# Joined row maxima by difference products, and the values of a key tile in two pieces

### What is the reference?

```python
q = (x @ Wq + bq).reshape(B, S, H, Dh)          # S = 1024, H = 16, Dh = 16
latent = x @ Wl + bl
k = (latent @ Wk + bk).reshape(B, S, H, Dh)
v = (latent @ Wv + bv).reshape(B, S, H, Dh)
scores = jnp.einsum('bihd,bjhd->bhij', q, k) * SCALE
attn = jax.nn.softmax(scores, axis=-1)
out = jnp.einsum('bhij,bjhd->bihd', attn, v).reshape(B, S, D)
out = out @ Wo + bo
```

### Which lines change?

The maximum of two row products S0 (first 512 keys) and S1 (last 512 keys) is also the maximum over S0 + relu(S1 - S0). In eleven joined sets of four products (four in unit 0, one in each later unit) TensorE accumulates S1 - S0 in one bank, with keys negated once by GpSimd; ScalarE takes its relu into SBUF; TensorE makes S0; and one VectorE instruction adds the two and reduces the sum to its maximum. A set so has six row matmuls, two ScalarE passes and two VectorE passes. GpSimd now casts the down weights. The value products of a key tile, but for the first and the last of a unit, are made in two pieces of 256 queries, one ahead of the fourth column product and one behind the burst. The core of the diff:

```diff
-WD_AT = (2, 5) + tuple(BURSTS * e + 4 for e in range(1, EXPERTS - 1))
+FIRST_ROWS = MAX_TILES // 4
+JOINED = tuple(range(2 * FIRST_ROWS, MAX_TILES, 4)) + tuple(MAX_TILES * u + 18 for u in range(1, UNITS))
+DIFFERENCE = {q + k: 2 * j + k for j, q in enumerate(JOINED) for k in range(2)}
+SUM_OF = {q + 2 + k: 2 * j + k for j, q in enumerate(JOINED) for k in range(2)}
+LEAD_DIFFERENCES = sum(n < MAX_TILES for n in DIFFERENCE)
+LEAST = -3.4028234e38
...
-EARLY_ROWS = (2, 6, 10)
-FIRST_ROWS = MAX_TILES // IB
+EARLY_ROWS = (2, 6, 8)
...
+        excess = [w2[k][:].bitcast(F32).rearrange("p (s f) n -> p s (f n)", s=2)[:, s] for k in range(2)
+                  for s in range(2)]
+
+        ks_negated = [w1[g // 2][:].rearrange("p c (h n) -> p c h n", h=PH)[:, g % 2] for g in range(GROUPS)]
...
+            for first in (n - 3, n - 2, n - 1, n):
+                if first in JOINED:
+                    p, jb = first % MAX_TILES // IB + (n - first) % 2, 0
+                    break
+            else:
+                if u == 0:
+                    jb, p = divmod(r, FIRST_ROWS)
+                else:
+                    p, jb = divmod(r, IB)
...
+        def reduced_by(n):
+
+            return sum(k not in DIFFERENCE for k in range(n + 1))
+
+        def wait_for_all_rows(pe):
+            pe.wait_ge(rows_max_done, reduced_by(UNITS * MAX_TILES - 1))
+            pe.wait_ge(excess_done, len(DIFFERENCE))
+
+        row_bank, row_before, last_in, in_ring = {}, {}, {}, 0
         for n in range(UNITS * MAX_TILES):
-            row_before[n], last_in[row_bank_of(n)] = last_in.get(row_bank_of(n)), n
+            if n in DIFFERENCE and n < MAX_TILES:
+                b = COL_BANK[DIFFERENCE[n] % len(COL_BANK)]
+            else:
+                b = ROW_BANK[in_ring % len(ROW_BANK)]
+                in_ring += 1
+            row_bank[n], row_before[n], last_in[b] = b, last_in.get(b), n
...
+            def negate_keys(g):
+
+                pool.wait_ge(k_loaded[g] if g else first_k_loaded, STACK_LOADED)
+                pool.tensor_scalar(ks_negated[g], ks[:, g, :, 0:NB], -1.0, 1.0, ALU.mult, ALU.mult)\
+                    .then_inc(k_negated, 1)
+
+            def down_weights(split):
+                pool.wait_ge(split.loaded, split.loaded_at)
+                pool.tensor_copy(split.parts[0], split.staged).then_inc(split.hi_done, 1)
                 lo_parts(split)
+
+            for e in range(2):
+                down_weights(split_d[e])
+            for g in range(GROUPS):
+                negate_keys(g)
+            for e in range(2, EXPERTS):
+                down_weights(split_d[e])
...
+            def excess_of(n):
+
+                k = DIFFERENCE[n]
+                if k >= len(excess):
+                    act.wait_ge(rows_max_done, reduced_by({j: m for m, j in SUM_OF.items()}[k - len(excess)]))
+                act.wait_ge(rows_full, n + 1)
+                act.activation(excess[k % len(excess)], bank[row_bank[n]][:], ACT.Relu).then_inc(excess_done, 1)
...
-                if n in WD_AT:
-                    hi_part(split_d[WD_AT.index(n)])
                 if r == BURSTS - 2 and u + 1 < UNITS:
                     maxima_to_rows(u + 1)
                 for hh in range(GH):
...
                         act.wait_ge(av_done, n - 1)
                     act.activation(probs[:, tile % P_SLOTS, :], col_bank((exp_done, tile + 1))[:], ACT.Exp,
                                    scale=SCALE).then_inc(exp_done, 1)
+                    if n and hh % 2 and AHEAD + GH * (n + 1) in JOINED:
+                        excess_of(AHEAD + GH * (n + 1) + hh // 2)
...
+            def row_product(n, keys, first, last):
+                u, hh, it, jb = row_of(n)
+                g, ib = divmod(u, IB)
+                rows, it = half_rows(hh), it + HT * ib
+                return pe.matmul(bank[row_bank[n]][:], qs[rows, g, hh % PH, it * P:(it + 1) * P],
+                                 keys[rows, hh % PH], start=first, stop=last)
+
+            def row_tile(n):
+
+                wait_for_row(n)
+                g, jb = n // MAX_TILES // IB, row_of(n)[3]
+                row_product(n, ks[:, g, :, jb * NB:(jb + 1) * NB], True, True).then_inc(rows_full, 1)
+
+            def difference(n, part):
+
+                g = n // MAX_TILES // IB
+                if part == 0:
+                    wait_for_row(n)
+                    row_product(n, ks[:, g, :, NB:TOKENS], True, False)
                 else:
-                    pe.wait_ge(*((q1_lo_done, 2) if n < 2 else (v1_done, 2)))
-
-                rows = half_rows(hh)
-                pe.matmul(bank[row_bank_of(n)][:], qs[rows, g, hh % PH, it * P:(it + 1) * P],
-                          ks[rows, g, hh % PH, jb * NB:(jb + 1) * NB],
-                          start=True, stop=True).then_inc(rows_full, 1)
+                    row_product(n, ks_negated[g], False, True).then_inc(rows_full, 1)
...
-            def values(n):
+            def values(n, part):
 
                 u, jt = divmod(n, BURSTS)
                 g, ib = divmod(u, IB)
+                if jt in (0, TT - 1):
+
+                    if part == 0:
+                        return
+                    queries = slice(0, NB)
+                else:
+                    queries = slice(part * NB // 2, (part + 1) * NB // 2)
                 if jt == 0 and u:
                     pe.wait_ge(o_done, u)
                 pe.wait_ge(exp_done, (n + 1) * GH)
                 for hh in range(GH):
-                    last = pe.matmul(bank[OUT_BANK][32 * hh:32 * hh + 32, :], v_aug[:, jt, GH * g + hh, :],
-                                     probs[:, (n * GH + hh) % P_SLOTS, :], start=(jt == 0),
+                    last = pe.matmul(bank[OUT_BANK][32 * hh:32 * hh + 32, queries], v_aug[:, jt, GH * g + hh, :],
+                                     probs[:, (n * GH + hh) % P_SLOTS, queries], start=(jt == 0),
                                      stop=(jt == TT - 1))
-                last.then_inc(av_done, 1)
+                if part:
+                    last.then_inc(av_done, 1)
...
-            for n in range(EARLY_ROWS[2], AHEAD):
-                if n == FIRST_ROWS:
-
-                    pe.wait_ge(q1_lo_done, 4)
-                    pe.wait_ge(v1_done, 4)
-                    pe.wait_ge(v_ones_done, 1)
+            for n in range(EARLY_ROWS[2], 2 * FIRST_ROWS):
+                row_tile(n)
+            for n in range(2 * FIRST_ROWS, MAX_TILES, 4):
+                for part in range(2):
+                    for k in range(2):
+                        difference(n + k, part)
+                for k in range(2, 4):
+                    row_tile(n + k)
+            for n in range(MAX_TILES, AHEAD):
                 row_tile(n)
                 if n == MAX_TILES + 5:
+                    pe.wait_ge(excess_done, LEAD_DIFFERENCES)
                     maxima(0)
+            pe.wait_ge(v_ones_done, 1)
             row = AHEAD
             for n in range(UNITS * BURSTS):
                 u, r = divmod(n, BURSTS)
...
                     pe.wait_ge(m_loaded, 32 * (u + 1))
                 if r == BURSTS - 2 and u + 1 < UNITS:
                     maxima(u + 1)
+                joined = row in JOINED
                 for hh in range(GH):
                     column_tile(n, hh)
-                    if row < UNITS * MAX_TILES:
+                    if joined:
+                        difference(row + hh // 2, hh % 2)
+                    elif row < UNITS * MAX_TILES:
                         row_tile(row)
                         row += 1
+                    if n and hh == GH - 2:
+                        values(n - 1, 0)
+                if joined:
+                    for k in range(2, 4):
+                        row_tile(row + k)
+                    row += 4
                 if n < CATCH_UP:
                     for _ in range(GH):
                         row_tile(row)
                         row += 1
                 if n:
-                    values(n - 1)
+                    values(n - 1, 1)
                 if n in EARLY_OUT:
 
                     tp = EARLY_OUT.index(n)
                     if tp == 0:
                         pe.wait_ge(split_o.done, 1)
                         pe.wait_ge(att1_done, EVEN_TURNED)
-                        pe.wait_ge(rows_max_done, UNITS * MAX_TILES)
+                        wait_for_all_rows(pe)
                     for t in range(2):
                         out_attention(tp, t)
                 if n == ROUTER_BURST:
                     transposes(NORM_ROUTER, 0, n_router)
-            values(UNITS * BURSTS - 1)
+            for part in range(2):
+                values(UNITS * BURSTS - 1, part)
...
+                if n in DIFFERENCE:
+                    return
                 dve.wait_ge(rows_full, n + 1)
+                if n in SUM_OF:
+
+                    more = excess[SUM_OF[n] % len(excess)]
+                    dve.wait_ge(excess_done, SUM_OF[n] + 1)
```

(59 more changed lines are left out.)

### Where does the old version spend its time?

The page is one execution under the profiler, slowest core; times in us unless marked ns, Lnnn a source line. Parts: engine busy times, 40 slices in busy tenths (PEclk is TensorE's granted clock), DMA queues, the critical chain, the costliest instruction groups (busy, mean ns, idle before and its releaser), DMA issues.

```text
span 490.6 us, 6925 instructions; the slowest of 8 cores (484.9 to 490.6 us)
## 1 busy us (share of the span) xinstructions
PE 420.1 (86%) x2588; PEld 197.7 (40%) x2588; DVE 345.9 (71%) x675; ACT 264.7 (54%) x470; POOL 154.6 (32%) x156
## 2 busy tenths in 40 slices
PE   1696789967577897989899898898888999999997
PEld 1356638446333211212122122123254665566656
DVE  5853657547686898999999999986475873344435
ACT  2674174536354205888988988997824423322240
POOL 2997728980414000100000000054032223222330
PEclk9998979979558755999999999999999999999999
DMA  7993000001001243000000000000000000000002
GB/s 207 261 273 82 0 1 2 0 0 44 1 0 33 53 99 75 2 25 23 1 24 3 23 24 0 24 2 2 1 0 1 1 0 1 0 3 1 0 1 86
DMA packets 16595, 16.92 MB, mean 34 GB/s; under 512 B 2865, under 2 KB 15026, under 8 KB 16562
## 3 DMA queue, kind: packets, MB, share of 16 engines
q1 hardware_dynamic: 16394, 16.37, 12.3%
q10 hardware_dynamic: 168, 0.11, 0.1%
HBM read 12.16 MB, written 1.05 MB: 27 GB/s over the span
## 4 chain that ended last, share of the span: by engine, by line
DVE 37%; PE 35%; ACT 7%; DMA 6%; POOL 5%; SPq 4%; issue 4%; ACTq 0%; DVEq 0%; POOLq 0%
DVE row_max L1653 26%; PE bank L1059 25%; DMA q_stack<-in_L_ffn_Wu_dram 4%; ACT r L1001 4%; SPq L565 3%; DVE r L1450 2%; PE bank L1307 2%; DVE r L1571 2%; PE bank L1295 1%; PE bank L1233 1%; PE bank L1317 1%; POOL k_stack L767 1%; PE bank L1073 1%; POOL rstd L727 1%; POOL x_tok L762 1%
## 5 line engine op out<-in xcount | busy, mean ns | idle before, releaser
L1653 DVE TENSOR_REDUCE row_max<-bank 128x1 f32<-128x512 f32 x256 | 154.7, 680 | 3.8 <-PE bank L1233 3.8
L1001 ACT ACTIVATE r<-bank 128x512 f32<-128x512 f32 x256 | 131.3, 606 | 18.6 <-PE bank L1295 18.5
L1233 PE MATMUL bank<-k_stack,q_stack 64*128 64x512 f16 x256 | 89.4, 421 | 4.7 <-issue 2.4
L1295 PE MATMUL bank<-q_stack,k_stack 64*128 64x512 f16 x256 | 75.4, 389 | 16.5 <-ACT r L1001 7.2
L1307 PE MATMUL bank<-r 128*32 128x512 f32 x512 | 69.1, 612 | 2.3 <-ACT r L1001 1.3
L820 POOL TENSOR_TENSOR r<-r 128x512 f16<-128x512 f32 x32 | 37.5, 1174 | 77.3 <-ACT r L1021 77.3
L1014 ACT ACTIVATE r<-bank 128x512 f32<-128x512 f32 x32 | 19.0, 597 | 75.7 <-PE bank L1059 75.6
L1295 PEld LDWEIGHTS bank<-q_stack,k_stack 64*128 64x128 f16 x256 | 18.1, 94 | 92.9 <-ACT r L1001 74.9
L1722 DVE TENSOR_TENSOR r<-r,bank 128x512 f32<-128x512 f32 x32 | 21.8, 685 | 44.8 <-PE bank L1059 43.5
L1059 PE MATMUL bank<-xT,wg_hi 128*128 128x512 f16 x128 | 43.3, 379 | 1.4 <-DVE xT L1470 1.1
L1059 PE MATMUL bank<-xT,wu_hi 128*128 128x512 f16 x128 | 43.3, 379 | 0.0
(11 more groups left out here) (224 smaller groups left out, 706.3 us busy)
## 6 DMA issues: line engine op xcount, KB each, us to landing
k_stack<-in_L_ffn_Wg_dram SPq DMA_DIRECT2D x1, 2048.0 KB, 12.6
q_stack<-in_L_ffn_Wu_dram SPq DMA_DIRECT2D x1, 2048.0 KB, 21.4
q_stack<-r SPq DMA_DIRECT2D x18, 64.0 KB, 2.3
k_stack<-r SPq DMA_DIRECT2D x18, 64.0 KB, 2.2
x_tok<-in_L_attn_x_dram SPq DMA_DIRECT2D x4, 256.0 KB, 4.1
wd_hi<-in_L_attn_w_dram SPq DMA_DIRECT2D x1, 1024.0 KB, 10.8
wd_lo<-in_L_attn_w_dram SPq DMA_DIRECT2D x1, 1024.0 KB, 13.4
r<-in_L_ffn_Wd_dram SPq DMA_DIRECT2D x4, 256.0 KB, 2.8
```

The lines of the kernel that those rows point to most:

```text
L1001: act.activation(probs[:, tile % P_SLOTS, :], col_bank((exp_done, tile + 1))[:], ACT.Exp, scale=SCALE).then_inc(exp_done, 1)
L1233: pe.matmul(bank[row_bank_of(n)][:], qs[rows, g, hh % PH, it * P:(it + 1) * P], ks[rows, g, hh % PH, jb * NB:(jb + 1) * NB], start=True, s ...
L1295: pe.matmul(col_bank((exp_done, tile + 1))[:], ks[rows, g, hh % PH, jt * P:(jt + 1) * P], qs[rows, g, hh % PH, ib * NB:(ib + 1) * NB], sta ...
L1653: dve.tensor_reduce(row_max[:, u % 2, it, hh, jb:jb + 1], bank[row_bank_of(n)][:], AX_X, ALU.max)\
```

### What were the times without the change?

| what | value |
|---|---|
| median of 3 runs | 494.08 us |
| the 3 runs | 492.57, 494.08 and 512.67 us |
| profiled execution, its own time | 492.37 us |
| its span on the slowest core | 490.6 us (cores: 484.9 to 490.6) |
| TensorE matmul busy | 420.1 us (86%) |
| VectorE busy | 345.9 us (71%) |
| ScalarE busy | 264.7 us (54%) |
| GpSimd busy | 154.6 us (32%) |
| row-maximum reductions, L1653 | 154.7 us in 256 instructions |
| share of them in the chain that ended last | 26% |
| exponentials, L1001 | 131.3 us in 256 instructions |

### What happened to the run time?

Slower: a run takes 0.64% more time than it did.

The change made the kernel slower by a little: in time the ratio of after to before is 1.0064 (95% interval 1.0032 to 1.0095), which from the 494.61 us of before in these comparisons is about 497.8 us. The raw median of the seven runs after, 515.1 us, counts runs in which some cores had a lower clock and isn't used; the profiled execution (515.1 us) had cores 6 and 7 at such a clock, so all lines of after are read from its core 4, whose span is 488.8 us.

The account below looks back on a forecast made before the run. The prediction took VectorE to bound the second attention stage. Savings of 2.5 us in unit 0 and 4.5 us in units 1 to 7 summed to 7 us, giving 487 us, with a range of 478 to 497 us.

Parts of the forecast that it names:

- VectorE set the pace: Second attention stage: VectorE is the limit, 32 row-maximum reductions taking 19.31 us of each unit's 19.87 us, without idle time.
- ScalarE's added passes are covered by its slack and by the weight casts that leave it: Joined sets: ScalarE's added passes of the differences were claimed to be covered, with no time charged for them.
- The 4.5 us forecast for units 1 to 7: Seven sets there: at most 8.4 us saved on VectorE, of which some 4.5 us left after TensorE's part.
- 0.65 was assumed: Joined sets: a two-operand VectorE pass priced at 0.65 us, so a set saves about two passes, 1.2 us.
- The 2.5 us forecast for unit 0: Four sets in unit 0: could save 4.8 us, counted as 2.5 us because TensorE is busy at the 1.2 GHz level.
- forecast at up to 1.46 us a burst: Two value pieces on TensorE: sixteen shorter load and matmul pairs at 91 ns, 1.46 us, making the burst 2.54 us.
- the strongest way to the other side: Load-bound value pieces: TensorE sets the pace at about 2.7 us a burst, kernel near 504 us; slower by over 2%: 0.12.

### Why was the prediction wrong?

The prediction was 487 us, 7 us faster, in a range of 478 to 497 us; the kernel came out at about 497.8 us, 3.2 us slower.

The main cause: the joined sets of units 1 to 7 put two more passes on ScalarE, which had no room for them. With those seven sets taken out and the rest of the change kept, the kernel ran in 490.3 us, 0.9901 of before (0.9872 to 0.9930), and a unit took 19.78 us (19.87 before) where the changed kernel needs 20.91. Each set saved VectorE two passes of 0.60 us, and made it stand 2.12 us for ScalarE's relu.

**The limit of the stage.** The forecast said that VectorE set the pace. It did, busy 29.79 of 30 us, and this part was right. What it missed is that ScalarE was level with it. A burst on VectorE is 4 x 0.60 = 2.4 us. On ScalarE it is four exponentials in 2.06 us and a wait of 0.33 us, 2.39 us, and that wait doesn't come from VectorE: a column product waits for the burst's first exponential to free a bank, the values follow it, then the next column product, for which ScalarE waits. The value pieces loosen this loop a little (in a plain burst after the change the fourth column product follows the first piece without a wait, at 213.03 us), which fits the longer period with whole values. The gain of relieving one engine ends at the other.

**The step that failed** is the sentence that ScalarE's added passes are covered by its slack and by the weight casts that leave it. The slack was read as an average: busy 26.96 of 30 us leaves 3 us in 12 bursts. The two relu passes come in one burst and take 2 x 0.48 = 0.96 us there: ScalarE then worked without a gap from 201.59 to 211.62 us, and VectorE stood in that time. That the idle thirds of a microsecond of the other bursts can't be gathered for them is read from the kernel and not tested: at most three column products (three banks) can lie ready for ScalarE, and at most four row products for VectorE. Cutting two of the burst's exponentials to 8 of 512 queries showed that the period pays for what is added there: from the first of two exponentials to the relu behind them was now 0.54 us where it had been 0.95, twice in the burst, so ScalarE had 0.82 us less to do; the period fell by 0.83, from 20.91 to 20.08 us, and the kernel to 492.1 us. That is still 0.30 us over a unit without a set (19.78), and VectorE stood 0.94 and 0.35 us. The added work that was left, 0.96 less 0.82, is 0.14 us of it; the rest stays open. Leaving out one of the two products of each difference, with ScalarE's work kept, left the period at 20.91 us on four of six cores (two cores had two longer ones of 22.2 us first), and so the two added products themselves cost nothing there. The casts had stood in the fifth burst of a unit and the sets stand in the second, so they freed nothing where the relu passes are; and without sets in the units the period was 19.78 us both with them on ScalarE (the kernel before with value pieces) and with them on GpSimd (sets in unit 0 alone).

**Time or place.** About half of the loss is the place of the relu passes in ScalarE's order: made ahead of the exponentials instead of behind, with the same work, the period was 20.43 us and the kernel level with before (0.9981, 0.9960 to 1.0003). VectorE still waited 0.93 and 0.71 us, more than the 1.2 us saved. The first of these waits ended with TensorE's sum product, which stands in its order behind the fourth column product, and that one had waited 0.45 us for an exponential to free its bank: ScalarE's delay reaches VectorE by the banks as well. The second was the relu's again: its difference was ready at 233.02 us, and it started at 233.90, behind two exponentials. Whether the set would pay with the sum products further ahead in TensorE's order, or the second relu further ahead in ScalarE's, was not tried. Two bursts later in the unit, away from the output copy, the set cost nearly the same: 20.74 us a unit, 1.0063 in time.

**The 4.5 us forecast for units 1 to 7** became a loss of 6.0 us (141.2 to 147.3 us for seven periods). VectorE's side of it was priced well: an add-and-reduce pass is 0.69 us long where 0.65 was assumed, and the next starts 0.6 us after it.

**The 2.5 us forecast for unit 0** were 3.8 us: from the first row reduction to the first unit's maximum 22.1 us before and 18.3 us after. There ScalarE has nothing else to do, and six products of a set, at a granted clock of 0.50 over 166 to 171 us (the 1.2 GHz level), take TensorE 1.4 us, little more than VectorE's two passes of 0.61 us. TensorE's timeline on core 4 of the changed kernel shows two sets 1.41 us apart (166.40 and 167.81), each of two products with negated keys among four others:

```profile
166.40 0.98 PE L1295 MATMUL bank<-w_hi,q_stack 64*128 64x512 f16 x2
166.83 1.56 PE L1295 MATMUL bank<-k_stack,q_stack 64*128 64x512 f16 x4
167.81 1.00 PE L1295 MATMUL bank<-w_hi,q_stack 64*128 64x512 f16 x2
```

**The value pieces** were forecast at up to 1.46 us a burst; in the strongest way to the other side they made TensorE's whole burst 2.7 us. They took 1.14 us, against 0.99 whole, and a plain burst of TensorE, its waits included, 2.39 us (212.46 to 214.85). Alone they changed nothing (1.0015, 0.9990 to 1.0040), and beside the sets they helped: with whole values the steady period was 21.24 us against 20.91, though the kernel's time (1.0070, 1.0044 to 1.0097) can't be told from the changed kernel's. The kernel did end slower, but not in the way that was named for it.

### What carries over to other kernels?

Before work is moved off the engine that sets the pace, write the cycle of the next one out from its timeline and follow its waits back. A wait that leads to the engine being relieved is slack; one that comes round to the helper itself, through banks and another engine's order, is not. Here 2.06 us of work and 0.33 us of such a wait were a full cycle of 2.39 us, though the busy share says 90%. Slack that lies in small pieces was not there for two added passes in one burst; a stage in which the helper stands idle, like unit 0 here, is where such a trade pays (the kernel with only those four sets was 1% faster). And in a shared in-order engine put the pass that others wait for ahead of those that nobody waits for yet: that order alone was worth 0.48 us a unit.

### What did the runs show of the hardware?

- Two row or column products on 64 rows each run side by side when they use different halves of the array: at 206.22 us a row and a column product start together, and in the sets of unit 0 (granted clock 0.50) six products of 0.59 to 0.62 us each by their mean finish in 1.4 us. The Trainium skill, "TensorE: Matmul & The Clock Gate", Part 3 on packing small matmuls, says that with a tile position for each instruction multiple matmuls run concurrently in the same array; the trace agrees. It fits this that leaving out one of the two products of each difference changed nothing in a unit's period: 20.91 us with and without it.
- ScalarE starts its next pass on a 128x512 PSUM bank 0.47 to 0.50 us after the last one, though each pass is 0.60 to 0.65 us long in the trace. The Trainium skill, "VectorE: DVE Perf Modes", section on the TRN2 errata, prices such a pass from PSUM at 172 cycles and one per element at 1.2 GHz, which for 512 elements is an estimate of 0.57 us; back to back the measured distance is shorter, and it is the distance that adds up to a burst.
- An add-and-reduce on VectorE appears as two instructions, the pass of 0.69 us and a read of the accumulator of 0.08 us, which is nearly hidden: the next pass in unit 0 starts 0.61 us after the one before (168.17 to 168.78 us). VectorE started such a pass 0.14 us after the relu that it waited for had ended (207.98 to 208.12 us), which tells a wait for ScalarE from one for TensorE where the row names the wrong one.
